# A fused cross-attention kernel: attention output scaled and added to the input in one pass per head

## Chip, cores and metric

The kernel runs on one core of one Trainium2 chip. The metric is the device time of one execution in microseconds (us); the number for a kernel is the median of its runs. A core has five engines with their own instruction streams: TensorE (PE: matrix products; PEld is its weight load), VectorE (DVE), ScalarE (ACT), GpSimd (POOL) and SyncE (SP, which issues the transfers here). They meet at semaphores. SBUF is the memory on the core; PSUM is the small memory that PE writes its products to, in eight banks.

## What is computed

64 batches, each with an input `x` of 256 rows by 256 features and a context of 77 rows. An alignment step mixes context into `x`; then three attention layers follow, four heads of 64 features each:

```python
for i in range(3):                                  # q = enc, k = v = context in layer 0, enc later
    Q, K, V = relu(q @ Wq + bq), relu(k @ Wk + bk), relu(v @ Wv + bv)
    scores = einsum(Qh, Kh) / sqrt(64)              # per head; keys whose row sums to 0 are masked
    attn = softmax(scores) * query_mask             # query_mask: 0 where the query row sums to 0
    out = einsum(attn, Vh) + q                      # the residual
    enc = layer_norm(out, gamma, beta)
    enc = leaky_relu(enc @ Wff + bff, 0.2) + enc
```

Where `attn` meets `Vh` the kernel works with exponentials that are not yet divided by their sum. V has a 65th column per head that holds the key mask, so the product brings the sum of the exponentials with it. The output rows then have to be multiplied by (1 / sum) times the query mask, one number per row and head, and `q` has to be added.

## The kernel before

A **unit** is one batch in one layer. Three batches (chains a, b, c) are in flight; a **round** takes each of them through the three layers, nine units, and there are 21 rounds and one last batch alone. The rounds 1 to 19 are a hardware loop on every engine (`fori` in `run_steps`), the others are written out.

The order of work is written by hand in `period(it, l, c)` and is the same list of steps for all engines; each engine runs those steps that it has a part in. One period works on three units at once: `project` (queries, keys and values of a unit), `attend` (the unit that was projected one period ago) and `feed` (the unit that was attended one period ago: layer norm and feed-forward). In three of nine periods an alignment step for a coming batch (`align_...`) is added; its last part, `align_out`, stands behind `mix` at the end of the period.

The steps that matter here, in the order of the code:

- `scores_0`, `maxes_0`: PE writes the scores of the first 128 query rows to banks 0 and 1 (L480), DVE takes row maxima from there (L782).
- `natural`: PE transposes the layer's input (L414), ACT copies it to `enc_n` with row sums (L589), DVE makes the query mask `keep_q` (L765).
- `scores_1`: the same for rows 128 to 255, to banks 2 and 3.
- `spread`, `maxes_1`, `center`: DVE finishes the statistics of the layer norm (L792, L820, L796, L824), POOL takes the square root (L689), DVE takes the maxima of the second half and makes `z` (L835).
- `queries`, `keys` on PE, then `norm`: PE transposes `z` (L525); this needs `z_rd`.
- four `turn` steps (PE transposes of the exponentials, L499, copied by DVE and ACT), `row`, `values`, `feed`, `leak`, `encode`.
- `mix`, the last step of `attend`: PE multiplies exponentials and V into bank 2 (rows 0 to 127) and bank 3 (rows 128 to 255), L515. DVE then does, for each half `s`: reciprocals of the four sums (L806), times the query mask (L810, `rscale`), times the mixed rows, all four heads in one instruction with a broadcast (L812, `att`), plus the input (L817, `res`). In front of the second `rscale` stands `bn_stats` of the first half (L792).

POOL's part next to `mix` is `encode` of the unit in `feed`: the sum with the feed-forward output (L697) and, unless the layer is the last, the low part of the split input (L702), each in two instructions of 128x256.

Banks 2 and 3 hold the mixed rows of one unit and then the second half's scores of the next. So `scores_1` on PE waits for DVE's semaphore on `att`:

```python
            def scores_1(u):
                pe.wait_ge(att_rd, u.n * ST)
                scores(u, 1)
```

Of the kernel before, what the change touches and what calls it, by code (L numbers as in the profile page):

```python
# [10 lines left out]
ALU = mybir.AluOpType  # L11
# [6 lines left out]
P = 128  # L18
LAYERS = 3
HEADS = 4  # L20
# [21 lines left out]
def build_program(nc, x_t, ctx_t, ctx_n, w_align, w_qkvf, columns, bv_row, identity, out_t):  # L42
    batches, D, S = x_t.shape
    T_CTX = ctx_n.shape[1]
    DT = D // P
    ST = S // P
    DH = D // HEADS
# [4 lines left out]
    VH = DH + 1  # L52
# [3 lines left out]
    with ExitStack() as ctx:  # L56
        def sb(name, shape, dt=F32):
            return ctx.enter_context(nc.sbuf_tensor(name, shape, dt))

        def sb3(name, shape, dt=F32):  # L60
            return [sb(f"{name}_{c}", shape, dt) for c in "abc"]

        def sem(name):
            return ctx.enter_context(nc.semaphore(name))
# [31 lines left out]
        enc_n = sb3("enc_n", [P, ST, D])  # L96
        enc_sum = sb3("enc_sum", [P, ST])
        keep_q = sb3("keep_q", [P, ST])
# [26 lines left out]
        nmax = sb("nmax", [P, ST, HEADS])  # L125
        prob = sb("prob", [P, ST, HEADS, S])
        prob_t = sb("prob_t", [P, HEADS, ST, S])
        rsum = sb("rsum", [P, ST, HEADS])
        rscale = sb("rscale", [P, ST, HEADS])
        att = sb("att", [P, ST, D])  # L130


        res = sb("res", [P, ST, D])
# [18 lines left out]
        ps = ctx.enter_context(nc.psum_tensor("ps", [P, 8, 512], F32))  # L152


        BANK_MIX = 2
# [28 lines left out]
        nat_rd, keepq_rd, keepbf_rd, q_rd, kraw_rd, row_rd = (sem(s) for s in ("nat_rd", "keepq_rd", "keepbf_rd", "q_rd", "kraw_rd", "row_rd"))  # L184
        kt_rd, none_rd, keepv_rd, vcol_rd, v_rd = (sem(s) for s in ("kt_rd", "none_rd", "keepv_rd", "vcol_rd", "v_rd"))
        max_rd, p_rd, ptd_rd, pta_rd = (sem(s) for s in ("max_rd", "p_rd", "ptd_rd", "pta_rd"))
        rsum_rd, rscale_rd, att_rd, res_rd = (sem(s) for s in ("rsum_rd", "rscale_rd", "att_rd", "res_rd"))
        bn_rd, mv_rd, var_rd, std_rd, stde_rd, rstd_rd, z_rd = (
            sem(s) for s in ("bn_rd", "mv_rd", "var_rd", "std_rd", "stde_rd", "rstd_rd", "z_rd"))
        lnt_rd, lnhi_rd, lnlo_rd, u_rd, ffl_rd, enc_rd = (sem(s) for s in ("lnt_rd", "lnhi_rd", "lnlo_rd", "u_rd", "ffl_rd", "enc_rd"))  # L190
# [150 lines left out]
        def _(pe):  # L341
# [133 lines left out]
            def scores(u, s):  # L475
                n = T_CTX if u.l == 0 else S
                for j in ISSUE_ORDER:
                    h = HEAD_OF_SLOT[j]
                    rows = slice(DH * (h % 2), DH * (h % 2) + DH)
                    mm = pe.matmul(bank2(2 * s + j // 2)[:, j % 2, 0:n], qt[u.c][rows, h // 2, s * P:(s + 1) * P],  # L480
                                   kt[u.c][rows, h // 2, 0:n], start=True, stop=True)
                    if j % 2 == 1:
                        mm.then_inc(sc_mm, 1)
# [5 lines left out]

            def scores_1(u):  # L490

                pe.wait_ge(att_rd, u.n * ST)
                scores(u, 1)

            def turn(u, j):
# [32 lines left out]
            def feed(u):  # L528
                pe.wait_ge(lnlo_rd, u.n * DT + DT)
                for m in range(DT):  # L530
# [3 lines left out]
            steps = dict(align_scores=align_scores, align_turn=align_turn, align_out=align_out,  # L534
                         natural=natural, queries=queries, keys=keys, row=row, values=values,
                         scores_0=scores_0, scores_1=scores_1, mix=mix, norm=norm, feed=feed)
            pe.wait_ge(const_in, 64)
            pe.wait_ge(const_rd, 4)
# [171 lines left out]
        def _(dve):  # L710
# [79 lines left out]
            def stats(u, s):  # L790
                dve.wait_ge(res_rd, u.n * ST + (s + 1))
                dve.bn_stats(bn[:, s, :], res[:, s, :]).then_inc(bn_rd, 1)  # L792
# [3 lines left out]
                dve.tensor_scalar(var[:, s:s + 1], mv[:, s, 1:2], D / (D - 1.0), None, ALU.mult).then_inc(var_rd, 1)  # L796

            def mix(u):
                att_h = att[:].rearrange("p s (h d) -> p s h d", h=HEADS)

                def mixed(s):
                    return ps[:, BANK_MIX + s, 0:HEADS * VH].rearrange("p (h d) -> p h d", h=HEADS)

                for s in range(ST):
                    dve.wait_ge(av_mm, u.n * ST + (s + 1))
                    dve.reciprocal(rsum[:, s], mixed(s)[:, :, DH]).then_inc(rsum_rd, 1)  # L806
                    if s == 1:
                        stats(u, 0)
                    dve.wait_ge(rsum_rd, u.n * ST + (s + 1))
                    dve.tensor_tensor(rscale[:, s], rsum[:, s], keep_q[u.c][:, s:s + 1].broadcast_to([P, HEADS]), ALU.mult).then_inc(rscale_rd, 1)  # L810
                    dve.wait_ge(rscale_rd, u.n * ST + (s + 1))
                    dve.tensor_tensor(att_h[:, s], mixed(s)[:, :, 0:DH], rscale[:, s].unsqueeze(2).broadcast_to([P, HEADS, DH]),  # L812
                                      ALU.mult).then_inc(att_rd, 1)
                    dve.wait_ge(att_rd, u.n * ST + (s + 1))
                    if s == 1:
                        dve.wait_ge(bn_rd, u.n * ST + 1)
                    dve.tensor_tensor(res[:, s, :], att[:, s, :], enc_n[u.c][:, s, :], ALU.add).then_inc(res_rd, 1)  # L817

            def spread(u):
                dve.bn_aggr(mv[:, 0, :], bn[:, 0, :]).then_inc(mv_rd, 1)  # L820
# [25 lines left out]
            def leak(u):  # L846
                dve.wait_ge(u_rd, u.n + 1)
                for m in range(DT):
                    dve.scalar_tensor_tensor(ff[:, m, :], ff[:, m, :], LEAK, ff[:, m, :], ALU.mult, ALU.max).then_inc(ffl_rd, 1)  # L849

            steps = dict(align_split=align_split, align_probs=align_probs, align_turn=align_turn, natural=natural, row=row,
                         mix=mix, spread=spread, center=center, norm_parts=norm_parts, leak=leak)

            def do(name, u):
# [40 lines left out]
```

## Time and profile before

| | |
|---|---|
| median of 3 runs | 3247.01 us (3245.71 to 3248.08) |
| the profiled execution, its own time | 3248.76 us |
| its span, first to last instruction | 3247.0 us |
| mean granted TensorE clock | 0.967 of full |
| PE busy | 2928.9 us, 90% |
| DVE busy | 2335.3 us, 72%, 7325 instructions |
| ACT busy | 1931.6 us, 59% |
| POOL busy | 1122.8 us, 35% |
| chain that ended last | PE 56%, DVE 24%, issue 11%, POOL 5%, ACT 3% |

The span and the execution's time differ by 1.8 us, which lies around the first and last instruction. PE is the busiest engine, but its share says only how much of the time it is occupied. The chain of waits says that for a quarter of the time the thing which everything else stood behind was a DVE instruction, so both engines have to be read together, place by place. A round repeats almost exactly, so one round, from 1500 to 1650 us, is read in detail.

### The profile page before, as it was taken

What the parts mean: (1) busy time and instruction counts of PE and PEld (TensorE: products, weight loads), DVE (VectorE), ACT (ScalarE), POOL (GpSimd) and SP (SyncE); (2) the same over time, 40 slices, a digit from 0 to 9 for tenths busy, and PEclk for the clock granted to TensorE, in tenths of its full rate; (3) what the DMA queues carried; (4) which work ended last, traced back from release to release, by engine and by line L of the source; (5) the groups of instructions that cost most, each with busy time, mean ns of one, the idle gap of its engine ahead of it and who ended that gap; (6) DMA issues with size and microseconds to landing.
All of it is one profiled execution on the core that took longest, in us unless ns stands there. A gap on an engine that the chain in (4) does not pass through costs nothing.

```text
span 3247.0 us, 72122 instructions
## 1 busy us (share of the span) xinstructions
PE 2928.9 (90%) x23552; PEld 2667.4 (82%) x23552; DVE 2335.3 (72%) x7325; ACT 1931.6 (59%) x5825; POOL 1122.8 (35%) x1540
## 2 busy tenths in 40 slices
PE   4999898999989898999999998989999898989895
PEld 4888888888888888888888888878888888888884
DVE  3777777777777777777777777777777777777773
ACT  2656565656656565666666565656566565656652
POOL 1333333333333333333333333333333333333321
PEclk8999999999999999999999999999999999999997
DMA  2000000000000000000000000000000000000000
GB/s 76 7 27 2 27 2 27 5 23 14 15 22 6 27 1 27 5 23 5 23 14 15 27 2 27 2 27 5 23 14 15 22 6 27 1 27 4 14 8 7
DMA packets 62567, 53.25 MB, mean 16 GB/s; under 512 B 20450, under 2 KB 62114, under 8 KB 62116
## 3 DMA queue, kind: packets, MB, share of 16 engines
q1 hardware_dynamic: 62116, 47.69, 4.9%
q8 instruction: 228, 3.74, 0.5%
q14 instruction: 223, 1.83, 0.2%
HBM read 30.89 MB, written 16.78 MB: 15 GB/s over the span
## 4 chain that ended last, share of the span: by engine, by line
PE 56%; DVE 24%; issue 11%; POOL 5%; ACT 3%; DMA 0%; DVEq 0%; SPq 0%; POOLq 0%; ACTq 0%
PE ps L515 13%; PE ps L499 8%; PE ps L343 8%; PE ps L345 6%; PE ps L344 6%; DVE nmax L782 5%; PE ps L525 4%; PE ps L480 4%; DVE bn L792 2%; DVE z L835 2%; DVE ln_hi L841 2%; PE ps L368 2%; DVE rscale L810 2%; DVE att L812 2%; DVE ln_lo L844 1%
## 5 line engine op out<-in xcount | busy, mean ns | idle before, releaser
L625 ACT ACTIVATE prob<-ps,nmax 128x256 f32<-128x256 f32 (+1 forms) x1536 | 526.1, 429 | 194.8 <-DVE nmax L782 193.5
L782 DVE TENSOR_REDUCE nmax<-ps 128x2 f32<-128x512 f32 (+1 forms) x768 | 399.4, 560 | 97.3 <-PE ps L480 67.6
L788 DVE COPY prob_t<-ps 128x512 f32<-128x512 f32 (+1 forms) x384 | 231.0, 601 | 209.5 <-PE ps L499 208.5
L689 POOL TENSOR_TENSOR std<-var,half 128x2 f32<-128x2 f32 x192 | 134.5, 700 | 608.6 <-DVE var L796 608.6
L499 PE MATMUL ps<-ident,prob 128*128 128x128 f32 (+1 forms) x2560 | 313.2, 274 | 3.7 <-ACT prob L625 3.7
L499 PEld LDWEIGHTS ps<-ident,prob 128*128 128x128 f32 (+1 forms) x2560 | 288.2, 143 | 4.5 <-ACT prob L625 4.5
L849 DVE SCALAR_TENSOR_TENSOR ff<-ff 128x256 f32<-128x256 f32 x384 | 145.3, 419 | 200.3 <-ACT ff L645 200.3
L343 PE MATMUL ps<-ln_hi,w_hi 128*128 128x256 f32 x768 | 230.1, 300 | 55.3 <-DVE ln_lo L844 55.3
L525 PE MATMUL ps<-ident,z 128*128 128x128 f32 x768 | 133.4, 297 | 102.4 <-DVE z L835 101.9
L638 ACT ACTIVATE ln_t<-ps,cols 128x256 f32<-128x256 f32 x384 | 204.0, 610 | 28.3 <-PE ps L525 28.2
L345 PE MATMUL ps<-ln_hi,w_lo 128*128 128x256 f32 x768 | 217.3, 283 | 0.0
L344 PE MATMUL ps<-ln_lo,w_hi 128*128 128x256 f32 x768 | 216.7, 282 | 0.0
L515 PE MATMUL ps<-v_a,prob_t 128*128 128x65 f32 (+1 forms) x1760 | 205.2, 274 | 0.9 <-DVE prob_t L788 0.9
L343 PEld LDWEIGHTS ps<-ln_hi,w_hi 128*128 128x128 f32 x768 | 146.2, 190 | 70.9 <-DVE ln_lo L844 70.9
L645 ACT ACTIVATE ff<-ps,cols 128x256 f32<-128x256 f32 x384 | 160.8, 469 | 73.2 <-PE ps L345 55.4
L515 PEld LDWEIGHTS ps<-v_a,prob_t 128*128 128x128 f32 (+1 forms) x1760 | 201.8, 192 | 2.5 <-issue 1.3
L525 PEld LDWEIGHTS ps<-ident,z 128*128 128x128 f32 x768 | 82.2, 146 | 140.8 <-issue 118.5
L515 PE MATMUL ps<-v_c,prob_t 128*128 128x65 f32 (+1 forms) x1680 | 195.8, 274 | 0.0
L515 PE MATMUL ps<-v_b,prob_t 128*128 128x65 f32 (+1 forms) x1680 | 195.8, 274 | 0.0
L515 PEld LDWEIGHTS ps<-v_b,prob_t 128*128 128x128 f32 (+1 forms) x1680 | 192.6, 192 | 1.3
L515 PEld LDWEIGHTS ps<-v_c,prob_t 128*128 128x128 f32 (+1 forms) x1680 | 192.6, 192 | 1.2
L632 ACT ACTIVATE prob_t<-ps 128x512 f32<-128x512 f32 (+1 forms) x384 | 189.9, 576 | 1.2 <-PE ps L499 1.0
(247 smaller groups left out, 9087.3 us busy)
## 6 DMA issues: line engine op xcount, KB each, us to landing
out_t<-final SPq DMA_DIRECT2D x64, 256.0 KB, 2.6
xt_a<-in_x_t SPq DMA_DIRECT2D x22, 256.0 KB
xt_b<-in_x_t SPq DMA_DIRECT2D x21, 256.0 KB
xt_c<-in_x_t SPq DMA_DIRECT2D x21, 256.0 KB
prob_t<-in_w_qkvf SPq DMA_DIRECT2D x6, 512.0 KB, 4.2
ct_a<-in_ctx_t SPq DMA_DIRECT2D x22, 77.0 KB
cn_a<-in_ctx_n SPq DMA_DIRECT2D x22, 77.0 KB
ct_b<-in_ctx_t SPq DMA_DIRECT2D x21, 77.0 KB
```

Source lines behind the costliest of these rows:

```text
L343: pe.matmul(out, a_hi, b_hi, start=first, stop=False)
L344: pe.matmul(out, a_hi, b_lo, start=False, stop=False)
L345: return pe.matmul(out, a_lo, b_hi, start=False, stop=last)
L499: mm = pe.transpose(bank2(j)[0:n, b, s * P:(s + 1) * P], prob[:, s, j, t:t + n], ident[:])
L515: mm = pe.matmul(ps[:, BANK_MIX + s, h * VH:(h + 1) * VH], prob_t[0:n, j, b, s * P:(s + 1) * P], v[u.c][0:n, b, h, :], start=b == 0, stop= ...
L525: mm = pe.transpose(bank2(BANK_ZT)[:, m, s * P:(s + 1) * P], z[:, s, m * P:(m + 1) * P], ident[:])
L625: act.activation(prob[:, s, j, 0:n], bank2(2 * s + j // 2)[:, j % 2, 0:n], ACT.Exp, bias=nmax[:, s, j:j + 1]).then_inc(p_rd, 1)
L632: act.activation(prob_t[0:n, j, 0:nb, :], bank2(j)[0:n, 0:nb, :], ACT.Copy).then_inc(pta_rd, 1)
L638: act.activation(ln_t[:, m, :], bank2(BANK_ZT)[:, m, :], ACT.Identity, bias=col(COL_BETA, u.l, m), scale=col(COL_GAMMA, u.l, m)).then_inc( ...
L645: ins = act.activation(ff[:, m, :], bank2(BANK_FF)[:, m, :], ACT.Identity, bias=col(COL_BFF, u.l, m))
L782: dve.tensor_reduce(nmax[:, s, 2 * pair:2 * pair + 2], bank2(2 * s + pair)[:, :, 0:n], AX.X, ALU.max, negate=True).then_inc(max_rd, 1)
L788: dve.tensor_copy(prob_t[0:n, j, 0:nb, :], bank2(j)[0:n, 0:nb, :]).then_inc(ptd_rd, 1)
```

## The change

The buffers `rsum` and `att` are gone. The reciprocals are written to four free columns of the PSUM bank that holds the mixed rows. `rscale` is now made by an instruction with one tensor input (in PSUM) and `keep_q` as one number per partition. The product with `rscale` and the sum with `enc_n` are one `scalar_tensor_tensor` instruction per head, four of 128x64 for each half. The semaphore `att_rd` is gone; `scores_1` on PE waits for `res_rd`.

```diff
             def scores_1(u):
-                pe.wait_ge(att_rd, u.n * ST)
+                pe.wait_ge(res_rd, u.n * ST)
                 scores(u, 1)
...
                 for s in range(ST):
+                    recip = ps[:, BANK_MIX + s, HEADS * VH:HEADS * VH + HEADS]
                     dve.wait_ge(av_mm, u.n * ST + (s + 1))
-                    dve.reciprocal(rsum[:, s], mixed(s)[:, :, DH]).then_inc(rsum_rd, 1)
+                    dve.reciprocal(recip, mixed(s)[:, :, DH]).then_inc(rsum_rd, 1)
                     if s == 1:
                         stats(u, 0)
                     dve.wait_ge(rsum_rd, u.n * ST + (s + 1))
-                    dve.tensor_tensor(rscale[:, s], rsum[:, s], keep_q[u.c][:, s:s + 1].broadcast_to([P, HEADS]), ALU.mult).then_inc(rscale_rd, 1)
+                    dve.tensor_scalar(rscale[:, s], recip, keep_q[u.c][:, s:s + 1], None, ALU.mult).then_inc(rscale_rd, 1)
                     dve.wait_ge(rscale_rd, u.n * ST + (s + 1))
-                    dve.tensor_tensor(att_h[:, s], mixed(s)[:, :, 0:DH], rscale[:, s].unsqueeze(2).broadcast_to([P, HEADS, DH]),
-                                      ALU.mult).then_inc(att_rd, 1)
-                    dve.wait_ge(att_rd, u.n * ST + (s + 1))
                     if s == 1:
                         dve.wait_ge(bn_rd, u.n * ST + 1)
-                    dve.tensor_tensor(res[:, s, :], att[:, s, :], enc_n[u.c][:, s, :], ALU.add).then_inc(res_rd, 1)
+                    for h in range(HEADS):
+                        ins = dve.scalar_tensor_tensor(res[:, s, h * DH:(h + 1) * DH], mixed(s)[:, h, 0:DH], rscale[:, s, h:h + 1],
+                                                       enc_n[u.c][:, s, h * DH:(h + 1) * DH], ALU.mult, ALU.add)
+                    ins.then_inc(res_rd, 1)
```

The stream of DVE at `mix` of chain c and the start of the next period, before (a number behind the names is partitions x elements; `ps` is PSUM):

```order
L806 RECIPROCAL rsum<-ps 128x4 [waits av_mm]
L792 BN_STATS bn<-res 128x6 [waits res_rd]
L810 TENSOR_TENSOR rscale<-rsum,keep_q_c 128x4 [waits rsum_rd]
L812 TENSOR_TENSOR att<-ps,rscale 128x256 [waits rscale_rd]
L817 TENSOR_TENSOR res<-att,enc_n_c 128x256 [waits bn_rd,att_rd]
L782 TENSOR_REDUCE nmax<-ps 128x2 [waits sc_mm] x2
```

The same place in the changed kernel (its lines have lower numbers, as two buffers are gone):

```order
L804 RECIPROCAL ps<-ps 128x4 [waits av_mm]
L790 BN_STATS bn<-res 128x6 [waits res_rd]
L808 TENSOR_SCALAR rscale<-ps,keep_q_c 128x4 [waits rsum_rd]
L813 SCALAR_TENSOR_TENSOR res<-ps,rscale,enc_n_c 128x64 [waits bn_rd,rscale_rd]
L813 SCALAR_TENSOR_TENSOR res<-ps,rscale,enc_n_c 128x64 x3
L780 TENSOR_REDUCE nmax<-ps 128x2 [waits sc_mm] x2
```

Nothing changes place. One of the two dependent steps behind `rscale` is gone with its wait, and four instructions without a wait between them stand in their place.

The stream of PE at the start of a period, in the changed kernel; before, `att_rd` stands where `res_rd` stands now, and the rest is the same:

```order
L412 MATMUL ps<-ident,enc_t_c 128x128 x3
L478 MATMUL ps<-kt_b,qt_b 128x256 [waits res_rd]
L478 MATMUL ps<-kt_b,qt_b 128x256 x3
L341 MATMUL ps<-enc_hi_c,w_hi 128x256 [waits v_rd,enclo_rd]
```

Behind `scores_1` on PE's queue stand `queries` (L341 to L343) and all that follows.

## Rows read from the trace of the kernel before

**Rows 1.** The page: span, and busy time of each engine.
```profile
span 3247.0 us, 72122 instructions
...
PE 2928.9 (90%) x23552; PEld 2667.4 (82%) x23552; DVE 2335.3 (72%) x7325; ACT 1931.6 (59%) x5825; POOL 1122.8 (35%) x1540
```

**Rows 2.** Timeline of DVE, 1508.5 to 1517 us (start, duration, engine, line, output<-inputs).
```profile
1510.49 0.40 DVE L792 BATCH_NORM_STATS2 bn<-res 128x6 f32<-128x256 f32 x1
1510.80 0.54 DVE L810 TENSOR_TENSOR rscale<-rsum,keep_q_a 128x4 f32<-128x4 f32 x1
1511.38 0.42 DVE L812 TENSOR_TENSOR att<-ps,rscale 128x256 f32<-128x256 f32 x1
1511.84 0.42 DVE L817 TENSOR_TENSOR res<-att,enc_n_a 128x256 f32<-128x256 f32 x1
1512.18 1.28 DVE L782 TENSOR_REDUCE nmax<-ps 128x2 f32<-128x512 f32 x2
1513.38 0.16 DVE L765 TENSOR_SCALAR keep_q_c<-enc_sum_c 128x2 f32<-128x2 f32 x1
```

**Rows 3.** Timeline of POOL, ACT and PE in the same stretch.
```profile
1509.73 1.59 POOL L702 TENSOR_TENSOR enc_lo_c<-enc_t_c,enc_hi_c 128x256 fp32r<-128x256 f32 x2
...
1512.68 0.20 ACT L589 ACTIVATION_READ_ACCUMULATOR enc_n_c<-ps 128x1 f32 x1
...
1511.93 1.14 PE L480 MATMUL ps<-kt_b,qt_b 64*128 64x256 f32 x8
...
1516.57 0.67 PE L525 MATMUL ps<-ident,z 128*128 128x128 f32 x4 [0.51 <-DVE z L835]
```

**Rows 4.** Single lines: duration in ns, minimum/median/maximum, first and last start.
```profile
L810 DVE TENSOR_TENSOR rscale<-rsum,keep_q_a x132: 144/328/766, 79.6 to 3231.6; 128x4 f32<-128x4 f32 x132
...
L812 DVE TENSOR_TENSOR att<-ps,rscale x384: 423/424/426, 79.8 to 3231.8; 128x256 f32<-128x256 f32 x192
```

**Rows 5.** Groups by line and form, DVE: busy us, mean ns, idle before.
```profile
L782 DVE TENSOR_REDUCE nmax<-ps 128x2 f32<-128x512 f32 x512 | 329.0, 685 | 92.4 <-PE ps L480 65.8 <-issue 26.5
...
L849 DVE SCALAR_TENSOR_TENSOR ff<-ff 128x256 f32<-128x256 f32 x384 | 145.3, 419 | 200.3 <-ACT ff L645 200.3
...
L782 DVE TENSOR_REDUCE nmax<-ps 128x2 f32<-128x154 f32 x256 | 70.4, 309 | 4.8 <-issue 2.8 <-PE ps L480 1.9
...
L796 DVE TENSOR_SCALAR var<-mv 128x1 f32<-128x1 f32 x384 | 59.1, 154 | 15.0
```

**Rows 6.** Timeline of DVE, POOL and PE, 1555 to 1566 us: mix of a layer 0.
```profile
1556.39 0.47 DVE L810 TENSOR_TENSOR rscale<-rsum,keep_q_a 128x4 f32<-128x4 f32 x1
...
1558.19 0.76 DVE L810 TENSOR_TENSOR rscale<-rsum,keep_q_a 128x4 f32<-128x4 f32 x1
...
1559.79 0.23 DVE L740 CAST ct_hi_a<-ct_a 128x154 fp32r<-128x154 f32 x1
...
1563.37 0.73 DVE L835 TENSOR_SCALAR z<-res,mv,rstd 128x256 f32<-128x256 f32 x2
...
1557.49 1.44 POOL L667 TENSOR_TENSOR xt_lo<-xt_a,xt_hi 128x512 fp32r<-128x512 f32 x1
...
1559.47 0.67 PE L480 MATMUL ps<-kt_b,qt_b 64*128 64x77 f32 x8 [1.95 <-DVE att L812]
...
1563.93 0.44 PE L525 MATMUL ps<-ident,z 128*128 128x128 f32 x1
```

**Rows 7.** Timeline of DVE and PE, 1524 to 1535 us: the turn of the loop.
```profile
1526.70 0.14 DVE L810 TENSOR_TENSOR rscale<-rsum,keep_q_b 128x4 f32<-128x4 f32 x1
...
1530.35 1.29 DVE L782 TENSOR_REDUCE nmax<-ps 128x2 f32<-128x512 f32 x2 [2.59 <-issue]
...
1534.75 0.44 PE L525 MATMUL ps<-ident,z 128*128 128x128 f32 x2 [1.55 <-DVE z L835]
```

**Rows 8.** Stretches: length, PE, PEld, DVE, ACT, POOL busy (count), granted clock.
```profile
1557.00:1559.50 2.50, 0.55 (x6) 0.32 (x5) 2.40 (x7) 0.84 (x4) 1.93 (x2) 1.00 0.31 105
1559.50:1565.00 5.50, 5.50 (x37) 5.33 (x38) 4.18 (x22) 3.47 (x13) 0.70 (x1) 0.69 0.26 78
```

More of the change, by code:

```diff
@@ L127, in build_program @@
         prob_t = sb("prob_t", [P, HEADS, ST, S])
-        rsum = sb("rsum", [P, ST, HEADS])
         rscale = sb("rscale", [P, ST, HEADS])
-        att = sb("att", [P, ST, D])
         res = sb("res", [P, ST, D])
@@ L186, in build_program @@
         max_rd, p_rd, ptd_rd, pta_rd = (sem(s) for s in ("max_rd", "p_rd", "ptd_rd", "pta_rd"))
-        rsum_rd, rscale_rd, att_rd, res_rd = (sem(s) for s in ("rsum_rd", "rscale_rd", "att_rd", "res_rd"))
+        rsum_rd, rscale_rd, res_rd = (sem(s) for s in ("rsum_rd", "rscale_rd", "res_rd"))
         bn_rd, mv_rd, var_rd, std_rd, stde_rd, rstd_rd, z_rd = (
@@ L798, in mix @@
             def mix(u):
-                att_h = att[:].rearrange("p s (h d) -> p s h d", h=HEADS)
                 def mixed(s):
```

## The prediction

> **What bounds the kernel now.** I read the page first, then the waits, and then the timeline of one round engine by engine. PE is busy for 90% of the span and DVE for 72% [rows 1]; both are on the chain, so the question at each `mix` is who waits for whom behind it. A round has nine mixes. They fall into four kinds.
>
> Kind A, three in a round, 63 in 21 rounds. The second half's `rscale` starts at 1510.80, `att` at 1511.38, `res` at 1511.84, the first maxima of the next unit at 1512.18 with no idle time between, `keep_q` at 1513.38 [rows 2]. DVE then runs without a pause to `z`, and PE, which has done queries and keys by then, sits idle for 0.51 us in front of L525 until `z` is there [rows 3]. The other two places of this kind in the round look the same. So from the end of PE's mix to `z` the chain is DVE's.
>
> Kind B, the first mix of a layer 0, once a round, 20 times (in the first round it isn't there in this form). PE's mix is half as long here, so both halves queue on DVE, from 1556.39 to 1559.79 [rows 6]. PE stands still for 1.95 us in front of `scores_1` until `att` is done [rows 6].
>
> Kind C, the mix at the turn of the loop, 18 times. DVE's next instruction comes 2.59 us after the last, with nothing to wait for but its own stream, and PE then waits 1.55 us for `z` [rows 7].
>
> Kind D, the other four. Behind three of them `align_out` stands on PE, so the maxima wait for PE however early DVE is ready; in the fourth the maxima read only 77 columns and `keep_q` waits for ACT's `enc_n`. A faster mix buys nothing there.
>
> **Why `rscale` is slow.** It handles four numbers per partition. At the turn of the loop, where POOL has finished, it takes 0.14 us [rows 7]. In kind A it takes 0.54 us [rows 2], and POOL is in L702 at that time, from 1509.73 to 1511.32 [rows 3]. In kind B it takes 0.76 us and ends at 1558.95, when POOL's L667 ends, at 1558.93 [rows 6]. Over all its executions it ranges from 144 to 766 ns, while `att`, just behind it under the same POOL traffic, has 423 to 426 [rows 4]. The difference between them: both tensor inputs of `rscale` are in SBUF, one of `att`'s is in PSUM. In the changed kernel every instruction of `mix` has an input in PSUM. The Trainium skill ("SBUF — State Buffer", Who interferes with whom) has the rule that a DVE instruction with two SBUF inputs fully blocks against a GpSimd instruction that reads SBUF and one with at most one does not; the trace agrees so far as it goes.
>
> **The change part by part.**
>
> 1. *Reciprocal into PSUM.* No DVE row writes to PSUM. I take no change. Bounds: 0.02 us less, and 0.16 us more, which would be as slow as the reduction over 154 columns (309 ns) [rows 5].
>
> 2. *`rscale` as tensor_scalar from PSUM.* The nearest row is `var`, 154 ns for one column [rows 5]. I take 0.16 us in every case. With the 0.04 us that lie between dependent instructions (1511.34 to 1511.38) [rows 2] the next one starts 0.20 us behind it.
>
> 3. *Four instructions of 128x64 instead of `att` and `res`.* L782 takes 685 ns for 512 columns and 309 for 154, so 1.05 ns per column [rows 5]. The same operation on 256 columns takes 419 ns (L849) [rows 5]; with 192 columns less that is 0.22 us. But two instructions with no dependence overlap: the pair of maxima takes 1.28 us and one of them 0.685, so the second starts 0.595 behind the first [rows 2, 5]; less 448 columns, a step of 0.13 us. I take the step: the next instruction can start 4 x 0.13 = 0.52 us behind the first, and the result is complete after 3 x 0.13 + 0.22 = 0.61 us. Upper bound 4 x 0.22 = 0.88 us, if they don't overlap. The Trainium skill ("VectorE: DVE Perf Modes", The DRAIN you can't avoid) speaks for that bound and against this change: the pipe is flushed after each operation, so one should save on the number of operations, which rises here. By that rule the sum would be the first rival's; the overlap in [rows 2] is why I take the other.
>
> 4. *PE's wait moves from `att` to `res`.* Behind it stand queries, keys and the rest of PE's stream. In kind A `att` ended at 1511.80 and the last of the four ends at 1511.00 + 0.61 = 1511.61, so the wait is no later. In kind C `att` ended at 27.30 and the new end is 27.51, but PE comes there at 29.6. No cost.
>
> **The sum, per kind.**
>
> A: first of the four at 1510.80 + 0.20 = 1511.00, DVE free at 1511.52 instead of 1512.18, 0.66 us earlier. `bn_stats`, from 1510.49 [rows 2], still holds the start of `rscale`, so that stays. Not all of it arrives: `keep_q` needs ACT's sums, complete at 12.88 [rows 3], and these hang on PE. So `keep_q` moves from 13.38 to 12.92, 0.46 us, and with it all up to `z`. PE can take that: it idled 0.51. 63 x 0.46 = 29 us. The first half's saving is covered by PE's second half of the mix.
>
> B: the first `rscale` starts at 56.39 as before; the four run from 56.59 to 57.20; `bn_stats` and 0.31 us later `rscale` (the distance in rows 2) at 57.55; the four from 57.75 to 58.36. PE starts `scores_1` 0.07 us later, at 58.43 instead of 59.47: 1.04 us. DVE is free at 58.27 instead of 59.79, but L740 there has its inputs in SBUF and POOL's L667 runs to 58.93 [rows 6], so I count 0.86 to 1.5 us. `z` was at 63.37 with its first half done 0.42 later, and PE at L525 at 63.93; now 62.93 and 62.89. I take 0.95 us: 20 x 0.95 = 19 us.
>
> C: the four from 26.90, DVE free at 27.42. Before, `res` started at 27.34 and freed DVE 0.34 later, at 27.68. 0.26 us, if the turn itself takes as long as before: 18 x 0.26 = 5 us.
>
> Rest: the last batch, alone, has three mixes on the chain, 1 us. In kind B PE's clock fell to half behind the idle time (mean 0.69 in the 5.5 us after it, 1.00 before) [rows 8]; with half the idle time it may not. Mostly `z` would then be late instead; I put 2 us.
>
> 29 + 19 + 5 + 3 = 56 us. The profiled execution took 3248.8, which gives 3192.8; it lies 1.8 above the median, so the prediction is **3191 us**.
>
> **The rivals.**
>
> *No overlap among the four.* The upper bound of point 3 holds. A: free at 1511.88, 0.30 us; B: `scores_1` 0.50 us earlier; C: 0.10 later. 19 + 10 - 2 = 27 us, **3220**. For it: nothing in the trace is as short and reads one input from each memory. Against: the overlap shows in every pair. 10%.
>
> *`rscale` goes on stalling*, as its number per partition and its output are in SBUF. A: free at 1511.90, 0.28 us, 18 us; C 5 us; B: the stall until 58.93 stays and the four end at 59.60, PE 0.2 later, -4 us. 19 us, **3228**. Against: `att`, with `rscale` and its output in SBUF, never stalls [rows 4]. 5%.
>
> *Slower: a short instruction is no cheaper than a long one.* If each of the four took L849's 0.42 us in series, the group would take 1.68 us. A: free at 1512.68, 0.50 later, 31 us; B: `scores_1` at 60.57, 1.1 later, 22 us; C 0.9 later, 16 us: about 70 us, **3317**. It decides from a step of (1512.18 - 1511.00) / 4 = 0.295 us on. 4%.
>
> *No change*: what DVE saves is handed to another wait in front of L525 (ACT's exponentials of the second half). ACT too has idle time in front of them in kind A, so little speaks for it; **3247**, 3%.
>
> **How the numbers follow.** The forecast gets 78%. Its own range: below, B worth 1.5 us (11 us more) and the clock 5 us more, 3175; above, point 1's upper bound, which costs A some 0.1 us beyond what the cap absorbs, and a slower turn, 3205. I widen it to take in the first rival: 3173 to 3225. A measurement tells a change of this kernel from none from about 0.2% on, 6.5 us. Faster by more: the forecast and the first two rivals, 93%, cut to 91% for what I haven't seen; within: 4%; slower: 5%.
>
> **What would show it.** `rscale` has one duration, about 0.16 us, wherever it stands; the four start 0.13 us apart; DVE's busy time falls by some 75 us for `rscale` alone (384 x 0.2); in kind A the maxima start about 0.72 us behind `rscale` (1.38 before) and PE's idle time for `z` is nearly gone; in kind B PE waits 0.9 us, not 1.95; at the turn PE waits 1.3 us for `z`. A step of 0.2 us or more, or an `rscale` over 0.2 us under POOL, proves me wrong; so does an idle time for `z` that stays at 0.5 us although DVE was 0.6 earlier.

## The result and the profile after

The changed kernel took 3224.28 us (median of 5 runs, 3216.47 to 3226.97) against 3248.08 us for the kernel before in the same session: a ratio of 0.9923, with a 95% interval of 0.9908 to 0.9939. It is faster, by 24 us where 57 were forecast, and just inside the upper edge of the range (3225). The profiled execution took 3222.62 us. The page of it:

```profile
span 3220.8 us, 72890 instructions
...
PE 2951.0 (92%) x23552; PEld 2681.1 (83%) x23552; DVE 2274.0 (71%) x8093; ACT 1928.4 (60%) x5825; POOL 1100.2 (34%) x1540
...
PE 69%; DVE 13%; issue 9%; POOL 5%; ACT 3%; DMA 0%; SPq 0%; POOLq 0%; ACTq 0%; DVEq 0%
```

DVE is busy for 61 us less than before, and the chain has gone from PE 56%, DVE 24% to PE 69%, DVE 13%. But PE is busy for 22 us *more* [rows 1], with the same 23552 instructions, and the mean granted clock is 0.960 against 0.967: the first sign of time at a lower clock.

The waits of PE for DVE (us in total, times, longest):

```profile
PE ps L523 <- DVE z L833: 54.0, 74, 4.3
...
PE ps L478 <- DVE res L813: 41.5, 43, 1.5
```

Before, the wait for `z` was 101.9 us in 139 places. It is nearly halved.

**Kind A** in the new trace, DVE first (compare [rows 2]):

```profile
1609.93 0.20 DVE L808 TENSOR_SCALAR rscale<-ps,keep_q_b 128x4 f32<-128x4 f32 x1
1610.17 0.86 DVE L813 SCALAR_TENSOR_TENSOR res<-ps,rscale,enc_n_b 128x64 f32<-128x64 f32 x4
1610.95 1.28 DVE L780 TENSOR_REDUCE nmax<-ps 128x2 f32<-128x512 f32 x2
1612.14 0.16 DVE L763 TENSOR_SCALAR keep_q_a<-enc_sum_a 128x2 f32<-128x2 f32 x1
...
1614.77 0.74 DVE L833 TENSOR_SCALAR z<-res,mv,rstd 128x256 f32<-128x256 f32 x2
```

Then PE and ACT in the same stretch (compare [rows 3]):

```profile
1611.09 1.13 PE L478 MATMUL ps<-kt_c,qt_c 64*128 64x256 f32 x8
1615.33 0.67 PE L523 MATMUL ps<-ident,z 128*128 128x128 f32 x4
...
1611.81 0.20 ACT L587 ACTIVATION_READ_ACCUMULATOR enc_n_a<-ps 128x1 f32 x1
```

`rscale` takes 0.20 us where it took 0.54. From its start to the maxima it is now 1.02 us, before 1.38: 0.36 us gained where I had forecast 0.66. `keep_q` starts at 1612.14, behind the maxima and 0.13 us behind ACT's sums, so the cap of 0.46 us that I had set isn't reached. PE's idle time in front of L523 is nearly gone (0.11 us on average in the three places, 0.49 before).

**Kind B** (compare [rows 6]), DVE and POOL, and then PE:

```profile
1540.85 0.20 DVE L808 TENSOR_SCALAR rscale<-ps,keep_q_a 128x4 f32<-128x4 f32 x1
1541.09 0.86 DVE L813 SCALAR_TENSOR_TENSOR res<-ps,rscale,enc_n_a 128x64 f32<-128x64 f32 x4
1541.87 0.23 DVE L738 CAST ct_hi_a<-ct_a 128x154 fp32r<-128x154 f32 x1
...
1545.45 0.73 DVE L833 TENSOR_SCALAR z<-res,mv,rstd 128x256 f32<-128x256 f32 x2
...
1540.46 1.26 POOL L665 TENSOR_TENSOR xt_lo<-xt_a,xt_hi 128x512 fp32r<-128x512 f32 x1
```

```profile
1542.01 0.67 PE L478 MATMUL ps<-kt_b,qt_b 64*128 64x77 f32 x8 [1.53 <-DVE res L813]
...
1544.33 1.82 PE L443 MATMUL ps<-ct_c,wk 128*128 128x77 f32 x8
1546.01 1.09 PE L523 MATMUL ps<-ident,z 128*128 128x128 f32 x4
```

The stall of 0.76 us is gone, PE waits 1.53 us instead of 1.95 (forecast: 0.9), and PE still runs at half clock behind it: the keys take 1.82 us, and the transposes of `z` 1.09 us where they take 0.67 at full clock. In the 19 rounds in the middle the keys take over 1.5 us 17 times; before, 10 times.

**Kind C**, the turn of the loop, on PE:

```profile
1510.24 2.08 PE L478 MATMUL ps<-kt_c,qt_c 64*128 64x256 f32 x8 [1.63 <-issue]
1512.25 1.11 PE L412 MATMUL ps<-ident,x_a 128*128 128x128 f32 x4
1513.29 2.08 PE L478 MATMUL ps<-kt_c,qt_c 64*128 64x256 f32 x8
...
1518.21 0.60 PE L523 MATMUL ps<-ident,z 128*128 128x128 f32 x4
```

The same instructions of the kernel before, at the turn that the prediction read and at the next one:

```profile
1527.96 1.13 PE L480 MATMUL ps<-kt_c,qt_c 64*128 64x256 f32 x8 [1.71 <-issue]
1529.03 0.65 PE L414 MATMUL ps<-ident,x_a 128*128 128x128 f32 x4
1529.61 1.13 PE L480 MATMUL ps<-kt_c,qt_c 64*128 64x256 f32 x8
...
1675.66 1.13 PE L480 MATMUL ps<-kt_c,qt_c 64*128 64x256 f32 x8 [2.08 <-issue]
1676.73 1.02 PE L414 MATMUL ps<-ident,x_a 128*128 128x128 f32 x4
1677.68 2.08 PE L480 MATMUL ps<-kt_c,qt_c 64*128 64x256 f32 x8
```

The idle time of the turn is no longer than it was, but the scores behind it take 2.08 us instead of 1.13. The turn at 1528 is not typical of the kernel before, though: both groups of scores are at full clock behind 5 of its 18 turns only, and at the other 13, as at 1676, part of them runs at half clock, mostly the later part. The stretch behind the turn in the changed kernel, as in [rows 8] (the granted clock is the third number from the right):

```profile
1510.00:1517.00 7.00, 6.76 (x29) 4.80 (x30) 3.95 (x14) 3.17 (x11) 0.70 (x1) 0.53 0.02 5
```

That is nearly all of it at the lower of the two levels, 1.2 GHz. Over the 18 turns the first scores behind the turn take 2.08 us 16 times; before they never reached that, and in 13 of 18 took 1.32 us or less. From the start of the first scores to the end of the second it is 4.84 us on average, 3.82 before. So the half clock behind the turn is not new; there is more of it.

To add this up I took, for every period of the 19 rounds in the middle of each trace, the time from PE's transposes of `z` (L525, here L523) to those of the next period. Mean us, with the places named by the mix that lies in the period; the three places of kind A agree within 0.01. The last column is the whole round.

| | A (each of 3) | B | behind B | turn | behind turn | round |
|---|---|---|---|---|---|---|
| before | 15.39 | 15.03 | 16.50 | 18.19 | 14.44 | 147.63 |
| the change | 15.04 | 14.22 | 16.73 | 18.91 | 14.12 | 146.43 |

The other two periods (17.62 and 19.69) are the same in both. The period with the turn is 0.7 us *longer* than before.

### The profile page after: what moved, and what is told of

Same layout as the page of the kernel before. It is cut to its first block, busy times and chain, and to the rows that moved or that the text cites. A ratio compares the mean times of both kernels' runs of the same rounds, so it can differ in the third digit from the quotient of the medians.

```text
span 3220.8 us, 72890 instructions
## 1 busy us (share of the span) xinstructions
PE 2951.0 (92%) x23552; PEld 2681.1 (83%) x23552; DVE 2274.0 (71%) x8093; ACT 1928.4 (60%) x5825; POOL 1100.2 (34%) x1540
## 4 chain that ended last, share of the span: by engine, by line
PE 69%; DVE 13%; issue 9%; POOL 5%; ACT 3%; DMA 0%; SPq 0%; POOLq 0%; ACTq 0%; DVEq 0%
PE ps L513 13%; PE ps L341 10%; PE ps L478 9%; PE ps L342 8%; PE ps L343 8%; PE ps L497 8%; PE ps L523 4%; PE ps L412 3%; PE ps L366 2%; DVE ln_hi L839 2%; DVE ln_lo L842 1%; PE ps L443 1%; PE ps L395 1%; DVE res L813 1%; DVE prob_t L786 1%
## 5 line engine op out<-in xcount | busy, mean ns | idle before, releaser
L341 PE MATMUL ps<-ln_hi,w_hi 128*128 128x256 f32 x768 | 230.2, 300 | 51.2 <-DVE ln_lo L842 51.2
L343 PE MATMUL ps<-ln_hi,w_lo 128*128 128x256 f32 x768 | 218.3, 284 | 0.0
L341 PEld LDWEIGHTS ps<-ln_hi,w_hi 128*128 128x128 f32 x768 | 146.9, 191 | 67.1 <-DVE ln_lo L842 67.1
L523 PE MATMUL ps<-ident,z 128*128 128x128 f32 x768 | 135.1, 301 | 61.8 <-DVE z L833 54.0
L478 PE MATMUL ps<-kt_c,qt_c 64*128 64x256 f32 (+1 forms) x1008 | 152.3, 428 | 31.3 <-issue 31.3
```

Source lines behind the costliest of these rows:

```text
L341: pe.matmul(out, a_hi, b_hi, start=first, stop=False)
L343: return pe.matmul(out, a_lo, b_hi, start=False, stop=last)
L523: mm = pe.transpose(bank2(BANK_ZT)[:, m, s * P:(s + 1) * P], z[:, s, m * P:(m + 1) * P], ident[:])
```

## The experiments

All against the kernel before on the same chip in the same session; medians in us.

| run | this | before | ratio | 95% interval |
|---|---|---|---|---|
| e1, fused pass alone | 3223.65 | 3245.94 | 0.9932 | 0.9919 to 0.9946 |
| e2, reciprocals in PSUM alone | 3225.58 | 3245.94 | 0.9930 | 0.9917 to 0.9944 |
| e3, rscale from SBUF | 3227.10 | 3245.94 | 0.9944 | 0.9930 to 0.9957 |
| e4, work ahead of the turn | 3246.09 | 3245.94 | 1.0001 | 0.9992 to 1.0010 |
| e6, change and 0.47 us of PE | 3223.47 | 3246.63 | 0.9925 | 0.9912 to 0.9939 |
| e7, before and 0.47 us of PE | 3251.05 | 3246.63 | 1.0012 | 1.0003 to 1.0021 |
| e8, change and fill | 3199.63 | 3246.63 | 0.9852 | 0.9836 to 0.9867 |
| e9, before and fill | 3242.64 | 3248.39 | 0.9986 | 0.9977 to 0.9995 |
| e10, fused pass and fill | 3221.76 | 3248.39 | 0.9922 | 0.9908 to 0.9935 |
| e11, PSUM and fill | 3212.14 | 3248.39 | 0.9890 | 0.9875 to 0.9905 |
| e12, change, fill, two rounds a turn | 3168.73 | 3248.39 | 0.9757 | 0.9744 to 0.9770 |
| e13, before, fill, two rounds a turn | 3209.73 | 3250.21 | 0.9876 | 0.9861 to 0.9891 |
| e14, e12 and 0.47 us of PE | 3180.36 | 3250.21 | 0.9784 | 0.9771 to 0.9798 |

### The two halves of the change, each alone

e1 keeps the fused pass and puts the reciprocals back to where they were:

```diff
-                    recip = ps[:, BANK_MIX + s, HEADS * VH:HEADS * VH + HEADS]
+                    recip = rsum[:, s]
...
-                    dve.tensor_scalar(rscale[:, s], recip, keep_q[u.c][:, s:s + 1], None, ALU.mult).then_inc(rscale_rd, 1)
+                    dve.tensor_tensor(rscale[:, s], recip, keep_q[u.c][:, s:s + 1].broadcast_to([P, HEADS]), ALU.mult).then_inc(rscale_rd, 1)
```

> The fused pass alone: reciprocals back in SBUF and rscale made by tensor_tensor as before, so it can stall under POOL. My theory (the gain of the change comes from rscale no longer stalling, the fused pass brings nothing): kind A, the first of the four starts at 1510.80 + 0.58, DVE is free 4 x 0.19 later at 1512.14 against 1512.18, so z and PE's idle time of 0.49 us for it stay; kind B, scores_1 0.4 us later than before. Sum 0 to +9 us, ratio 1.000 to 1.004 to the kernel before, rscale again between 0.14 and 0.77 us. The rival (the fused pass is what pays): ratio 0.992 to 0.995, as with the whole change.

e2 is the kernel before with only the reciprocals and `rscale` changed:

```diff
-                    dve.reciprocal(rsum[:, s], mixed(s)[:, :, DH]).then_inc(rsum_rd, 1)
+                    recip = ps[:, BANK_MIX + s, HEADS * VH:HEADS * VH + HEADS]
+                    dve.reciprocal(recip, mixed(s)[:, :, DH]).then_inc(rsum_rd, 1)
...
-                    dve.tensor_tensor(rscale[:, s], rsum[:, s], keep_q[u.c][:, s:s + 1].broadcast_to([P, HEADS]), ALU.mult).then_inc(rscale_rd, 1)
+                    dve.tensor_scalar(rscale[:, s], recip, keep_q[u.c][:, s:s + 1], None, ALU.mult).then_inc(rscale_rd, 1)
```

> The reciprocals in PSUM and rscale as tensor_scalar alone; att and res stay two instructions of 128x256, scores_1 waits for att. My theory: rscale 0.20 us everywhere, kind A 0.34 us less for DVE and att 0.34 us earlier, kind B scores_1 0.8 us earlier: 3 x 0.34 + 0.8 = 1.8 us a round, 38 us in 21 rounds, less what the turn of the loop takes back: if that is tied to the faster rounds (clock), the ratio is 0.988 to 0.993 and the period with the turn is 0.7 us longer than before; if it is tied to the longer instruction stream of the fused pass (36 more DVE instructions in the loop body), this kernel does not have it and comes out at 0.988 with the turn as before. The rival that the fused pass is what pays: ratio 0.998 to 1.000.

e3 is the change with `recip = rsum[:, s]` and nothing else:

> As the change, but the reciprocals in SBUF: rscale is tensor_scalar with its one tensor input in SBUF. Theory 1 (only two tensor inputs in SBUF stall): rscale 0.15 to 0.20 us everywhere, ratio as the whole change, 0.992. Theory 2 (this form stalls under POOL too, as keep_q does, which took up to 0.92 us with one SBUF input): rscale up to 0.5 to 0.77 us in kinds A and B, ratio 1.000 to 1.004 as with the fused pass alone. The second would show that it is PSUM as the source that pays, not the form of the instruction.

My theory of e1 fell: the fused pass alone gives 0.993, and so does the other half alone, and both together. What `rscale` takes (ns, minimum/median/maximum), first with the change, then in e1, then in e3:

```profile
L808 DVE TENSOR_SCALAR rscale<-ps,keep_q_b x126: 202/214/223, 94.0 to 3109.5; 128x4 f32<-128x4 f32 x126
```

```profile
L809 DVE TENSOR_TENSOR rscale<-rsum,keep_q_a x132: 144/328/639, 73.6 to 3201.7; 128x4 f32<-128x4 f32 x132
```

```profile
L809 DVE TENSOR_SCALAR rscale<-rsum,keep_q_b x126: 211/292/817, 90.8 to 3113.1; 128x4 f32<-128x4 f32 x126
```

e3's rows decide for its theory 2: it is the input in PSUM that takes the stall away, not the form with one tensor input. Four numbers per partition read from SBUF by `tensor_scalar` still take up to 0.82 us. (The time that went with theory 2, 1.000 to 1.004, was missed as e1's was: the ratio is 0.9944.) It isn't the pointer either: `keep_q` has a constant, its one tensor input is in SBUF, and before the change it took up to 0.92 us:

```profile
L765 DVE TENSOR_SCALAR keep_q_a<-enc_sum_a x66: 155/159/924, 62.3 to 3215.0; 128x2 f32<-128x2 f32 x66
```

The Trainium skill ("SBUF — State Buffer", Who interferes with whom) says that `tensor_scalar` can enter a mode that takes the ports which DVE shares with GpSimd as well, and then contends with it; these rows agree. The prediction had told that section's rule without this condition: an instruction with at most one input in SBUF keeps clear of GpSimd only outside such a mode.

Why e1 gained is in another engine's rows. POOL's L702, before, and the same line in e1 (us busy, mean ns):

```profile
L702 POOL TENSOR_TENSOR enc_lo_b<-enc_t_b,enc_hi_b 128x256 fp32r<-128x256 f32 x84 | 67.2, 818 | 0.0
```

```profile
L701 POOL TENSOR_TENSOR enc_lo_b<-enc_t_b,enc_hi_b 128x256 fp32r<-128x256 f32 x84 | 59.3, 724 | 0.0
```

The 818 is a mean of two kinds. The instructions of L702 with the first half's `res` beside them took 0.90 to 0.92 us, the others 0.72 to 0.73, and e1 has none over 0.75:

```profile
L702 POOL TENSOR_TENSOR enc_lo_b<-enc_t_b,enc_hi_b x84: 719/817/924, 113.1 to 3108.0; 128x256 fp32r<-128x256 f32 x84
```

```profile
L701 POOL TENSOR_TENSOR enc_lo_b<-enc_t_b,enc_hi_b x84: 712/722/746, 106.5 to 3078.3; 128x256 fp32r<-128x256 f32 x84
```

`res` had two inputs in SBUF and held POOL up in its turn; in e2, which keeps `res`, the line has 818 ns as before. The fused pass reads one input from PSUM. POOL ends its pass 0.19 us earlier, and `rscale` with it: in e1 it takes 0.35 us in kind A instead of 0.54. I had looked at the stall from DVE's side alone.

By place, in the same measure as above:

| | A (each of 3) | B | behind B | turn | behind turn | round |
|---|---|---|---|---|---|---|
| e1, fused alone | 15.17 | 15.15 | 16.39 | 17.85 | 14.37 | 146.60 |
| e2, PSUM alone | 15.05 | 14.62 | 16.47 | 18.86 | 14.18 | 146.60 |

The halves differ plainly at A and B, and yet the rounds come out equal: what e2 gains there it gives back in the period with the turn. In e1 none of the 18 turns has the first scores at 2.08 us, in e2 all 18 have. The longer instruction stream isn't the reason, since e2 has it no more than before.

### What one of the four instructions costs

> The changed kernel with groups of six equal VectorE instructions ahead of its main part (no other engine works there), each group without a wait inside: the four of the change (128x64, PSUM and SBUF in, scale as a pointer to one SBUF number per partition), the same with the scale as a constant, with both inputs in SBUF, with and without pointer, tensor_tensor of 128x64, tensor_scalar of 128x4 from PSUM and SBUF with and without pointer, reciprocals of 128x4 into PSUM and into SBUF. In the kernel the four took 0.277 us each with a step of 0.19, where I had predicted 0.22 and 0.13. If it is the pointer, the groups with a constant show 0.22 and 0.13 and those with a pointer 0.28 and 0.19, wherever the input is; if it is the input from PSUM, both groups from PSUM show the larger pair; if it is neither, all show the same. A reciprocal into PSUM: within 0.02 us of one into SBUF.

e5 ran once, in 3237.69 us. The groups of six of e5, timeline (duration of the whole group):

```profile
30.86 1.24 DVE L756 SCALAR_TENSOR_TENSOR res<-ps,rscale,z 128x64 f32<-128x64 f32 x6
32.14 0.88 DVE L757 SCALAR_TENSOR_TENSOR res<-ps,z 128x64 f32<-128x64 f32 x6
33.05 1.26 DVE L758 SCALAR_TENSOR_TENSOR res<-z,rscale 128x64 f32<-128x64 f32 x6
34.35 0.90 DVE L759 SCALAR_TENSOR_TENSOR res<-z 128x64 f32<-128x64 f32 x6
...
37.14 0.87 DVE L762 TENSOR_SCALAR res<-ps,rscale 128x4 f32<-128x4 f32 x6
38.04 0.51 DVE L763 TENSOR_SCALAR res<-ps 128x4 f32<-128x4 f32 x6
38.58 0.89 DVE L764 TENSOR_SCALAR res<-z,rscale 128x4 f32<-128x4 f32 x6
39.50 0.52 DVE L765 TENSOR_SCALAR res<-z 128x4 f32<-128x4 f32 x6
40.05 0.53 DVE L766 RECIPROCAL ps<-ps 128x4 f32<-128x4 f32 x6
40.62 0.53 DVE L767 RECIPROCAL res<-ps 128x4 f32<-128x4 f32 x6
```

It is the pointer. With the scale as a constant one takes 0.215 us (mean of its group) and the step is (0.88 - 0.215) / 5 = 0.13 us, nearly my two numbers (0.22 and 0.13); with the scale as one SBUF number per partition it is 0.277 and (1.24 - 0.277) / 5 = 0.19, and where the other input lies changes it by 0.005 us at most. `tensor_scalar` on 4 columns goes from 0.154 to 0.214. A reciprocal into PSUM costs no more than one into SBUF. So every instruction with a pointer costs some 0.06 us, and `mix` has five of them per half. The overlap that I argued for is there: six at 0.277 with no overlap would be 1.66 us. The rule that I had weighed against it from the Trainium skill ("VectorE: DVE Perf Modes", The DRAIN you can't avoid), that the next operation waits for the pipe to empty, did not hold in these groups. The same section adds, and the prediction left out, that a next operation that is not held starts earlier; with that these groups agree (a step of 0.13 us for 0.215, 0.19 for 0.277).

### Work for PE ahead of the turn

e4 adds matmuls whose result nobody reads:

```diff
                     mm.then_inc(av_mm, 1)
+                if u.l == LAYERS - 1 and u.c == CHAINS - 2:
+                    for _ in range(16):
+                        pe.matmul(ps[:, 0, 0:D], w_hi[:, 0, 0, 0, 0:P], w_hi[:, 0, 0, 0, :], start=True, stop=True)
```

> The changed kernel with 16 more matmuls of 128x256 behind PE's mix of the last unit but one of each round, into a part of bank 0 that nobody reads, so that PE has work while its stream turns the loop. If the time that the change gives back at the turn is PE at half clock behind its idle time, the stretch behind the turn runs at full clock, the period with the turn falls from 18.9 to about 17.9 us, and the kernel takes 15 to 20 us less than the change: ratio 0.986 to 0.988. If it is the turn itself that got longer, the extra matmuls bring nothing or cost up to 0.2 us a round: ratio 0.992 to 0.994.

Neither range was met: it takes 22 us more than the change. The 16 matmuls don't run inside the idle time. The turn starts behind them, with 1.98 us of idle time still to come (mean of 18; 1.74 with the change), so their 2 us are added in full. The first scores behind the turn did get back to 1.14 us in most rounds, and scores to `z` took 6.22 us on average instead of 7.65. The clock answers to what PE did before, but this is the wrong place to pay for it.

### Does time add up at kind A?

e6 puts four such matmuls behind the mix of `u.l == 1, u.c == 2` of the change, e7 does the same to the kernel before.

> The changed kernel with four more matmuls of 128x256 (0.12 us each, 0.47 us) behind one mix of kind A in each round, where PE is now the bound. If times add up: 21 x 0.47 = 10 us more than the change, ratio 0.995 to 0.996. If what PE gains at the places of kind A and B is given back by time at half clock behind the turn of the loop (so that the rounds of all variants so far came out at 146.4 to 146.6 us): most of the 10 us is absorbed, ratio 0.992 to 0.9935, and fewer rounds have scores_0 behind the turn at half clock (2.08 us, in 15 of 18 rounds with the change) than before the addition.

> The kernel before with the same four matmuls at the same place. There PE idles 0.49 us for z, so this is the control for the slack: ratio 0.999 to 1.001 if the idle time of kind A was free, as I took it in the prediction; 1.003 if it was not.

e7: 4 us, just above the expected ratio of 1.001, and 0.07 us in the period concerned, so 0.40 of 0.47 us went into idle time, as the profile had said. e6: the period in which the matmuls stand grows by 0.44 us in every round, and the kernel takes as long as without them (0.9925 against 0.9923). The period with the turn went from 18.91 to 18.09 us, and the first scores behind it take over 2 us in 7 of 18 rounds instead of 16. The period of kind B became 0.48 us longer, and the one behind the turn 0.34. So with this kernel time gained or lost at one place moves the stretches at half clock somewhere else.

### Filling PE's wait in kind B

```diff
             def scores_1(u):
+                if u.l == 0 and u.c == 1:
+                    pe.wait_ge(v_rd, u.n + 1)
+                    for _ in range(8):
+                        pe.matmul(ps[:, BANK_V, 0:D], w_hi[:, 0, 0, 0, 0:P], w_hi[:, 0, 0, 0, :], start=True, stop=True)
                 pe.wait_ge(res_rd, u.n * ST)
                 scores(u, 1)
```

> The changed kernel with eight matmuls of 128x256 ahead of PE's wait in kind B (0.94 us of 1.53 us idle), into a bank that is free. They cost nothing where they stand. If the half clock behind this wait comes from the idle time: queries and keys behind it run at full clock (keys 1.01 instead of 1.82 us), PE then waits for z, kind B gets 0.1 to 0.4 us shorter and so does the period behind it: 4 to 15 us less than the change, ratio 0.988 to 0.991, unless the turn of the loop takes it back, in which case the ratio stays at 0.992. If the idle time is not what lowers the clock, the keys stay at 1.82 us.

```profile
1532.97 1.20 PE L493 MATMUL ps<-w_hi 128*128 128x256 f32 x8
1534.75 0.67 PE L478 MATMUL ps<-kt_b,qt_b 64*128 64x77 f32 x8 [0.58 <-DVE res L817]
...
1536.86 1.01 PE L443 MATMUL ps<-ct_c,wk 128*128 128x77 f32 x8
...
1538.75 0.67 PE L527 MATMUL ps<-ident,z 128*128 128x128 f32 x4 [0.88 <-DVE z L837]
```

The eight run while PE would wait. The keys are back to 1.01 us, and PE now waits 0.88 us for `z`: the half clock had been hiding that kind B is DVE's. It is B in all rounds alike, 13.83 us (13.82 to 13.84). This alone brings 24 us over the change, more than the 4 to 15 that I had expected: the periods behind B and with the turn became shorter too (16.41 for 16.73, 18.46 for 18.91).

The fill has to be on both sides before the change can be weighed:

> The kernel before with the eight matmuls in PE's idle time of kind B, as in the filled version of the change: what the fill is worth without the change. z bounds PE there (it was 0.14 us ahead of PE), so kind B goes from 15.03 us on average to 14.7 and the period behind it from 16.50 to 16.35: 0.5 us a round, 10 us, ratio 0.996 to 0.998. If the fill were worth as much here as in the change (24 us), the ratio would be 0.992.

> The fused pass alone (reciprocals in SBUF, rscale by tensor_tensor) with the fill, so that both parts of the change can be weighed with the half clock of kind B out of the way. Kind A 0.21 us less than before in each of three places, kind B nothing or up to 0.2 more: 0.5 us a round under the filled kernel before, ratio 0.991 to 0.994. If the half clock alone made the parts look alike, this one must now lie clearly above the next.

> The reciprocals in PSUM alone (att and res as before) with the fill. Kind A 0.33 us less in three places, kind B 0.6 us less: 1.6 us a round under the filled kernel before, 34 us, ratio 0.985 to 0.988, that is nearly all of the filled change (0.985). If the fused pass were needed for it, the ratio would stay at 0.991 or above.

| with the fill | A (each of 3) | B | behind B | turn | behind turn | round |
|---|---|---|---|---|---|---|
| e9, before | 15.39 | 14.77 | 16.40 | 18.42 | 14.35 | 147.43 |
| e10, fused alone | 15.18 | 14.53 | 16.42 | 18.60 | 14.17 | 146.58 |
| e11, PSUM alone | 15.05 | 14.19 | 16.40 | 18.50 | 14.41 | 145.98 |
| e8, both | 15.04 | 13.83 | 16.41 | 18.46 | 14.31 | 145.45 |

Now the three are apart: 0.9922, 0.9890 and 0.9852, against 0.9986 for the filled kernel before, which gained less by the fill than I had expected (0.996 to 0.998). e11 is above what I expected (0.985 to 0.988): PSUM alone brings some 70% of it. At A the two halves don't add up (0.21 and 0.34 give 0.35), since the fused pass works there by shortening a stall that PSUM removes altogether; at B they give a little more than their sum (0.24 and 0.58, 0.94 together). From e9 to e8 the change is worth 41 to 43 us: 43 between the medians, 41 when each is taken against the kernel before in its own session.

### Two rounds in one turn of the loop

```diff
-            with fori(0, ROUNDS - 2) as it:
-                rounds(it + 1)
+            with fori(0, (ROUNDS - 3) // 2) as it:
+                rounds(it * 2 + 1)
+                rounds(it * 2 + 2)
+            rounds(ROUNDS - 2)
             rounds(ROUNDS - 1)
```

> The change with the fill and two rounds in one turn of the hardware loop (9 turns and one more round written out, instead of 19 iterations). Each turn that goes takes PE's 1.7 us of idle time with it and the half clock behind it: the period with the turn from 18.5 to about 15.5 us, 9 or 10 times, 25 to 30 us less than the filled change: 3170 to 3176 us, ratio 0.977 to 0.979. If the turn's cost were in fetching the instructions, which are as many as before, the ratio would stay near 0.985.

> The kernel before with the fill and two rounds in one turn of the loop, as the pair to the version of the change that has both. There the kinds A and B of the change add up, by the filled runs, to 3 x 0.35 + 0.94 = 2.0 us a round. If the half clock was what hid part of it, the change is worth at least 21 x 2.0 = 42 us between these two kernels: this one at 3212 to 3218, ratio 0.989 to 0.991. If the change is worth 25 us whatever stands around it, this one comes out at 3194 to 3198, ratio 0.984.

> The changed kernel with fill and two rounds a turn, and the four matmuls (0.47 us) behind one mix of kind A in each round, which cost nothing in the unfilled change. With most of the half clock gone times should add up: 21 x 0.44 = 9 us more, 3175 to 3180, ratio 0.978 to 0.979. If PE's work at kind A is free for another reason, the ratio stays at 0.976.

e12 takes 3168.73 us, 2.4% less than the kernel before and the fastest here; it is 1 us below its range. 8 turns are left of 18, and each of the ten that go takes some 3 us with it. Between e13 and e12, with the fill on both sides, the change is worth 39 to 41 us (41 between the medians, 39 by their own sessions). e13 itself came out 2 us below its range, and the change's worth 1 to 3 short of the 42 that I had asked for; it is far from 25. In e14 the four matmuls cost 10 to 12 us instead of nothing (again by sessions and between medians): times add up again, as expected (9).

## Why the prediction was wrong

By place, in us over the whole kernel (the difference per round from the first table, times 21, or 18 for the turn). The last column is the same for the pair with the fill, e9 and e8:

| term | forecast | measured | with the fill |
|---|---|---|---|
| A, three a round | 29 | 22 | 22 |
| B | 19 | 17 | 20 |
| behind B | 0 | -5 | 0 |
| turn of the loop | 5 | -13 | -1 |
| behind the turn | 0 | 7 | 1 |
| last batch and clock | 3 | -2 | -2 |
| sum | 56 | 26 | 40 |

The spans differ by 26.2 us without the fill and by 40.2 with it.

- **What bounds, and where.** The sorting into kinds held: A and B gained, of the four periods that I had said would gain nothing two (17.62 and 19.69) are the same to 0.01 us while the other two, behind B and behind the turn, moved by +0.23 and -0.32, and PE's idle time for `z` in kind A is nearly gone. The reading of kind C did not hold.
- **`rscale`.** The mechanism held: it has one duration under all POOL traffic. Its size was off, 0.20 to 0.22 us instead of 0.16, because of the pointer, and so beyond the 0.2 us that I had named as a sign of being wrong. Its busy time fell by 55 us (136 to 82), not by 75.
- **The four instructions.** The overlap held; the step was 0.19 us, not 0.13, and one took 0.277, not 0.22. The row that I scaled, L849, has a constant where these have a pointer. Five pointers at 0.06 us are 0.3 us per half, and that is the difference between the 0.66 us that I had for DVE in kind A and the 0.36 that came. The cap of 0.46 wasn't reached. This is the 7 us in A.
- **PE's wait moved to `res`.** Free in kind A, as said. In kind B, PE waits 1.53 us instead of 0.9: the same 0.3 us twice. That B's period came near its forecast all the same is partly luck. I had DVE free 1.5 us earlier, before POOL's L667 ends, counted only 0.86 us of that as sure, because L740 would then wait for POOL, and took 0.95. The pointers' 0.6 us fell into the time that I had given to this wait: DVE was free 0.9 us earlier, 0.15 us behind POOL's end, and the cast (here L738) took 0.23 us as before.
- **The step that failed is the clock and the turn.** I gave the clock 2 us, upward, and kind C 5 us. The turn alone lost 13. The term for kind C came from a single turn, with 1.55 us of idle time for `z` [rows 7]. That was one of the five out of 18 with 1.4 us or more; at the other 13 PE had at most 0.32 us, so an earlier `z` could bring next to nothing there, and part of the scores ran at half clock at each of these 13 even before the change. The mean of the 18 is 0.46. In the changed kernel PE ran the first scores at half clock in 16 of 18 rounds and became the bound: from the scores to `z` 7.65 us instead of 6.78. In kind B the half clock stayed, in more rounds than before, although the wait became shorter. With the stretch behind B at full clock on both sides (e9, e8) the change is worth 41 to 43 us, and with ten of the 18 turns gone as well (e13, e12) 39 to 41 us. So of the some 32 us between forecast and result, 15 to 19 were given back by PE at half clock. The pair shows where: behind B, where the fill removed the half clock, and above all at the turn, whose 13 us went to 1 (both kernels take 7.04 us there from the scores to `z`), while the 7 gained behind it went to 1 too. Of the rest 7 us are the pointer at A, and 6 are the 5 us forecast for a turn that lost 1 even with the fill.
- **The rivals.** "No overlap" has nearly the time that came, 3220, by another way: its mechanism is excluded by e5. That `rscale` would go on stalling is excluded by its rows; e3 shows that it would have with the reciprocals in SBUF.

What stays open is why one variant has the half clock behind the turn and another not. The fused pass alone and the whole change have the same mean idle time at the turn (1.74 us each) and next to none for `z` in the three mixes of kind A (0.11 to 0.12 us); the one has the first scores at half clock in none of 18 rounds, the other in 16. By variant, the two kernels with the reciprocals in PSUM have it in 16 (the change) and 18 (e2), those with the reciprocals in SBUF in none (e1, e3); each count is from one profiled execution, but e5, which is the change with the groups ahead of it, has it in all 18 again. With the fill the counts are 5 (e9), 10 (e10), 9 (e11) and 9 (e8), so they don't go by the place of the reciprocals there. Why is not shown. That the idle time goes along with it is shown for kind B (e8), where filling it restored the clock each time. It isn't enough to foretell the turn.

## What to carry to other kernels

Where PE's clock falls behind a wait, price the wait and what runs at half clock behind it together, and measure a change with that wait filled on both sides: here the plain comparison hid some 40% of the gain and made three different edits look alike. When an instruction is slow only under another engine's traffic, look at both engines' rows: one edit took the stall away, another shortened it by no longer delaying the other side. Look at every pass of a place that repeats before one of them goes into a sum: the one turn read here was one of five of its kind in 18. And scale a duration only from a row of the same operands; a scale per partition instead of a constant is a cost of its own, paid by each of the many small instructions.

## What the runs showed of the hardware

- A pointer to one number per partition costs a VectorE instruction 0.06 us (0.215 to 0.277 for 128x64, 0.154 to 0.214 for 128x4), from PSUM or SBUF alike; a VectorE write to PSUM costs nothing extra (0.53 us for six reciprocals both ways).
- `tensor_scalar` on four numbers per partition in SBUF took up to 0.82 us under GpSimd (e3); with the input in PSUM it never took over 0.224.
- An addition of VectorE with both inputs in SBUF lengthened the GpSimd instructions beside it from 0.72 us to between 0.90 and 0.92 (818 ns in the mean of their line, 724 in e1).
- A turn of the hardware loop costs PE 1.5 to 2.2 us of idle time, and matmuls queued ahead of it don't fill that.
- Eight idle-time matmuls, 1.2 us of work, put into a wait of 1.5 us brought the matmuls behind it to full clock in every round (keys 1.01 us; without the fill over 1.5 us in 17 of 19 rounds).
